# Splitting the expert layer's weight chunks on VectorE in pieces between the gates, in place of GpSimd

### Which function is being tuned?

```python
gate_base = xf @ Wg.T
up_base = xf @ Wu.T
base_out = jax.nn.silu(gate_base) * up_base @ Wd.T
expert_w = ...   # the softmax weights of the two largest of 8 router logits, else 0
def expert_step(acc, params):
    g_lora = xf @ Ag_e.T @ Bg_e.T * SCALING
    u_lora = xf @ Au_e.T @ Bu_e.T * SCALING
    h = jax.nn.silu(gate_base + g_lora) * (up_base + u_lora)
    d_delta = h @ Ad_e.T @ Bd_e.T * SCALING
    return (acc + d_delta * we[:, None], None)
```

### Which lines change?

VectorE makes the low part of chunks 3 to 10, in pieces of 512, 512 and 384 columns. The first piece is behind gate (f-2, 1), the second behind gate (f-1, 0), and the third, which counts up `ring_split`, behind gate (f-2, 2). The low part of the down weights is made in 11 pieces of 512 columns, one behind each gate from the one that follows (5, 2). GpSimd keeps chunks 0 to 2 alone.

```diff
--- before.py
+++ after.py
@@ -1786,9 +1786,36 @@
                 ins.then_inc(um_made, 1)
             um_low(2)
             um_low(3)
+            def chunk_low(f, i):
+
+                c = slice(512 * i, min(512 * (i + 1), CH))
+                dve.wait_ge(ring_high, f + 1)
+                last = dve.tensor_tensor(ring[:, f % 3, 1, c], STG[:, 2048 * (f % 2):2048 * (f % 2) + CH][:, c],
+                                         ring[:, f % 3, 0, c].bitcast(F32), ALU.subtract)
+                if i == 2:
+                    last.then_inc(ring_split, 1)
+
+            def down_low(f):
+
+                c = slice(512 * f, 512 * (f + 1))
+                dve.wait_ge(wd_high, f // 4 + 1)
+                last = dve.tensor_tensor(WDT[:, NF * 512:][:, c], WDF[:, c], WDT[:, c].bitcast(F32), ALU.subtract)
+                if f % 4 == 3 or f == NF - 1:
+                    last.then_inc(wd_split, 1)
+
             for k in range(1, len(gates)):
                 gated(k)
                 gated_low(k)
+                f, n = gates[k]
+                if n == 1 and 1 <= f < NF - 2:
+                    chunk_low(f + 2, 0)
+                if n == 0 and 1 <= f - 1 < NF - 2:
+                    chunk_low(f + 1, 1)
+                if n == 2 and 1 <= f < NF - 2:
+                    chunk_low(f + 2, 2)
+                w = k - gates.index((5, 2)) - 1
+                if 0 <= w < NF:
+                    down_low(w)
             dve.wait_ge(hs_split, len(gates))
             for n in (1, 2):
                 dve.wait_ge(*full(("z", n)))
@@ -1887,14 +1914,9 @@
                                    over(lag2[:, 1, c, :].bitcast(F32), P), ALU.mult).then_inc(lag_tiles_rest, 1)
             pool.wait_ge(agu_high, 1)
             low_rest(agu[:, 1, :], STG[:, 6144:7200], agu[:, 0, :]).then_inc(agu_split, 1)
-            for f in range(NF):
+            for f in range(3):
                 pool.wait_ge(ring_high, f + 1)
                 low_rest(ring[:, f % 3, 1, :], STG[:, 2048 * (f % 2):2048 * (f % 2) + CH], ring[:, f % 3, 0, :]).then_inc(ring_split, 1)
-                if 7 <= f < 10:
-                    j = f - 7
-                    w = slice(2048 * j, 2048 * j + 512 * min(4, NF - 4 * j))
-                    pool.wait_ge(wd_high, j + 1)
-                    low_rest(WDT[:, NF * 512:][:, w], WDF[:, w], WDT[:, w]).then_inc(wd_split, 1)
 
 
 def _constants():
```

### What did one profiled run look like?

How to read it: one execution, slowest core, us unless ns; L and a number is a source line. 1 busy time by engine, 2 the same in 40 slices (tenths; PEclk the granted TensorE clock), 3 DMA queues, 4 the chain that set the end, 5 groups by cost and what they waited for, 6 DMA issues and landing times.

```text
span 595.8 us, 7531 instructions
## 1 busy us (share of the span) xinstructions
PE 542.0 (91%) x2802; PEld 430.5 (72%) x2802; DVE 354.5 (59%) x725; ACT 270.0 (45%) x500; POOL 156.9 (26%) x182
## 2 busy tenths in 40 slices
PE   6789999989999998999999898859498999989997
PEld 3556666767788867888888786749476777767775
DVE  5486379878889975654654665871736434444410
ACT  4855303178964346543544535223216545563300
POOL 5500200220754051221121133306020242784000
PEclk9999999999999999999999999968799999999999
DMA  9430133070060305104200203001003322110000
GB/s 348 171 141 2 52 161 141 1 281 3 0 274 2 151 0 191 49 1 150 89 2 1 88 1 110 25 0 50 0 1 156 150 102 98 48 50 1 1 36 36
DMA packets 7380, 47.08 MB, mean 79 GB/s; under 512 B 816, under 2 KB 1072, under 8 KB 4272
## 3 DMA queue, kind: packets, MB, share of 16 engines
q1 hardware_dynamic: 7344, 46.59, 20.7%
HBM read 45.54 MB, written 1.05 MB: 78 GB/s over the span
## 4 chain that ended last, share of the span: by engine, by line
PE 60%; DVE 21%; ACT 11%; issue 4%; POOL 3%; DMA 1%; SPq 0%; DVEq 0%; ACTq 0%
PE bank L460 12%; PE bank L462 11%; PE bank L461 11%; PE bank L542 4%; DVE STG L1756 2%; PE bank L970 2%; PE bank L968 2%; PE bank L969 2%; PE bank L471 2%; PE bank L786 2%; PE bank L710 1%; PE bank L689 1%; PE bank L749 1%; POOL STG L1845 1%; PE bank L532 1%
## 5 line engine op out<-in xcount | busy, mean ns | idle before, releaser
L1877 POOL TENSOR_SCALAR PW<-PW,CONST 128x256 f32<-128x256 f32 x64 | 30.0, 482 | 122.8 <-DVE CONST L1667 112.7
L1816 POOL TENSOR_TENSOR RING<-STG,RING 128x512 fp32r<-128x512 f32 (+1 forms) x33 | 39.5, 1227 | 77.3 <-ACT RING L1253 77.3
L1316 DVE TENSOR_TENSOR PTW<-bank,PTW 128x512 fp32r<-128x512 f32 x32 | 22.1, 690 | 47.0 <-ACT PTW L1013 47.0
L1756 DVE TENSOR_TENSOR STG<-STG,bank 128x512 f32<-128x512 f32 x33 | 22.5, 683 | 36.2 <-ACT STG L1281 36.0
L1226 ACT ACTIVATE PW<-bank,CONST 128x256 f32<-128x256 f32 x32 | 15.2, 475 | 56.1 <-DVE CONST L1659 56.0
L460 PE MATMUL bank<-XT,RING 128*128 128x512 f32 x88 | 35.3, 402 | 4.8 <-POOL RING L1816 2.9
L1845 POOL TENSOR_SCALAR STG<-STG,CONST 128x512 f32<-128x512 f32 x24 | 19.2, 819 | 76.3 <-DVE CONST L1486 76.3
L461 PE MATMUL bank<-XT,RING 128*128 128x512 f32 x88 | 34.3, 390 | 0.0
L462 PE MATMUL bank<-XT,RING 128*128 128x512 f32 x88 | 34.3, 390 | 0.0
L661 PE MATMUL bank<-FCT,XT 128*128 128x512 f32 x128 | 30.6, 393 | 1.9 <-DVE XT L1316 1.9
L460 PE MATMUL bank<-WO,CC 128*128 128x512 f32 x64 | 27.1, 423 | 4.8 <-DVE CC L1316 2.5
(11 more groups left out here) (305 smaller groups left out, 1563.6 us busy)
## 6 DMA issues: line engine op xcount, KB each, us to landing
STG<-in_queries SPq DMA_DIRECT2D x4, 2176.0 KB, 8.5
STG<-in_mlp SPq DMA_DIRECT2D x11, 704.0 KB, 4.1
STG<-in_values SPq DMA_DIRECT2D x4, 1280.0 KB, 6.8
STG<-in_fc SPq DMA_DIRECT2D x4, 1024.0 KB, 5.8
STG<-in_pj SPq DMA_DIRECT2D x4, 1024.0 KB, 5.0
STG<-in_fold_qk SPq DMA_DIRECT2D x1, 2048.0 KB, 11.7
STG<-in_fold_vo SPq DMA_DIRECT2D x1, 2048.0 KB, 7.6
WDF<-in_wd SPq DMA_DIRECT2D x2, 1024.0 KB, 6.9
```

The source lines that it names most:

```text
L1316: dve.tensor_tensor(dst, psum(x)[:, :] if src is None else src, high.bitcast(F32), ALU.subtract).then_inc(*freed(x))
L1756: dve.tensor_tensor(hh[k % 2], sg[k % 2], bank[bank_of[x] + 1][:, :], ALU.mult).then_inc(*freed(x))
L1816: last = pool.tensor_tensor(dst[:, s], raw[:, s], high[:, s].bitcast(F32), ALU.subtract)
L1877: last = pool.tensor_scalar(pw[:, b % 4, i, :], pw[:, b % 4, i, :], mxs[:, u + 4 + i:u + 5 + i], 1.0, ALU.mult, ALU.mult)
```

### How long did it take before?

| | us |
|---|---|
| median of 3 executions | 600.25 (598.81 to 602.45) |
| the profiled execution | 597.97, span 595.8 |
| TensorE matmul busy | 542.0 (91%) |
| VectorE busy | 354.5 (59%) |
| ScalarE busy | 270.0 (45%) |
| GpSimd busy | 156.9 (26%) |
| GpSimd's subtractions in RING, 33 of them | 39.5, mean 1.227 each |
| VectorE's gate products (1756), 33 | 22.5, mean 0.683 each |
| the chain that ended last, by engine | TensorE 60%, VectorE 21%, ScalarE 11% |

### What happened to the run time?

Change in run time: +5.7%.

The kernel after the change takes 635.0 us (median of 4, 634.93 to 635.79) against 600.71 us before (598.81 to 602.45): a ratio of 1.0574, 95% interval 1.054 to 1.0609, so 34.3 us slower.

What follows compares the result with a forecast made beforehand. The prediction took TensorE to set the pace in the gated stage. Eight chunk waits (21 us) plus down-weight pieces (2 us) minus time regained (3 us) gave 20 us more, so 620.3 us, range 614 to 627.

Steps and rivals of the forecast that it cites:

- TensorE sets the pace in this stage: In the gated stage before the change, TensorE is busy 9.86 of 10 us in a plain stretch.
- the split would stop it at the first base product of each of eight chunks: Chunks four to eleven: TensorE's first base matmul waits for the last piece, late behind the gate; 8 x 2.6 = 21 us.
- 2.6 us more per chunk: First base matmul starts near 504.33 instead of 501.72, after second piece, product, cast, low half, last piece and hand-overs.
- the first piece falls into idle time: On VectorE, the first piece fits the idle 3.6 us ahead of the base gate and costs nothing.
- three down-weight pieces cost 2 us: Three down-weight pieces on VectorE stand ahead of the same product: 3 x 0.69 = 2 us more.
- the sum: Gated stage: 21 us of chunk waits plus 2 for down weights minus 3 regained gives 20 us more.
- about 3 us come back: Where GpSimd also splits down weights, TensorE loses 2.6 us; that mostly returns, with a little later on.
- The other side of the forecast: Last piece hidden in VectorE's idle time before its matmul: only the 3 us gain stays, 597 us; chance of faster 0.03.
- the strongest case that it named: Strongest way to the other side: last piece runs early in VectorE's idle time, 597 us; chance of faster 0.03.
- The forecast 20 us: Whole kernel: predicted net slowdown, 21 + 2 - 3 = 20 us, so 620.3 us.

### Why was the prediction wrong?

The main cause of the 34.3 us: the low part of each chunk's last 384 columns was placed on VectorE behind the gate that comes right ahead of the chunk's first matmul. That made eight waits of TensorE, and each was followed by a stretch at half clock. With the same work on VectorE but all pieces early, the kernel took 599.9 us, as before the change (599.8). With the waits kept and filled with matmuls that nothing uses, it took 620.0 us, with the clock at 1.00 through the whole stage. So some 20 us are the waits and some 15 us the clock. With only those last 384 columns in the late place it took 626.0 us, so they alone cost 26 of the 34 us.

Point by point:

- That TensorE sets the pace in this stage, and that the split would stop it at the first base product of each of eight chunks: this held. The forecast was 2.6 us more per chunk; in the first five chunks TensorE's weight load was idle for 3.06 us against 0.56, so 2.5.
- That the first piece falls into idle time: held, it ends before the base gate's SiLU. VectorE's idle time there, ahead of the base gate's product, was 3.64 us in the kernel before:

```profile
498.84 0.69 DVE L1756 TENSOR_TENSOR STG<-STG,bank 128x512 f32<-128x512 f32 x1 [3.64 <-ACT STG L1281]
```

  With all three pieces there, the wait shrank to 0.48 us in the first five chunks, so the idle time had room for the whole chunk. The second and third piece didn't need a place of their own.
- That three down-weight pieces cost 2 us: as waits this held. TensorE was idle 0.6 us longer in each of three chunks (3.66 against 3.06), 1.8 us, and with the down weights back on GpSimd the idle time fell by 1.8 us. The time fell by 7.8 us (627.2 against 635.0), as the mean clock was higher too, 0.951 to 0.962 against 0.946 to 0.949: the sum had the same term missing here.
- That about 3 us come back, since GpSimd no longer delays the chunks when it splits the down weights: held. In the kernel before, TensorE was idle for 2.60, 1.07 and 1.25 us at the three chunks in question and not for 0.56, 3.2 us in all, and no such delay is left after the change. The idle time agrees: it rose by 18.8 us, and 8 x 2.5 + 1.8 - 3.2 = 18.6. The other side of the forecast, 597 us if the last piece ran in VectorE's idle time, wasn't reached when this was run (599.9): in those three chunks the down-weight pieces still stood ahead of the product, and TensorE was idle for 1.42 us each time.
- The step that failed: the sum priced each matmul at the pace of the trace before, where the clock stood at 1.00 through the whole stage. It had no term for a change of clock, and the strongest case that it named was on the fast side. The forecast 20 us come near the 18.8 us of waits. The missing term is 14.2 us: the same 620 matmuls were busy 158.5 us and not 144.3. The clock fell to half, 1.2 GHz of 2.4, at each of the eight waits, by one-microsecond windows between 1.2 us before TensorE started again and 0.7 us after, and a matmul then started every 0.43 us and not every 0.23. This is shown and not only argued: 11 matmuls in each wait held the clock at 1.00 in the whole stage, though the next chunk's DMA load and VectorE's pieces stood at the same places.

The Trainium skill (TensorE: Matmul & The Clock Gate, "Part 1: The HAM clock gate") says that a monitor sets the clock by how busy TensorE has been recently, with half and full rate as its two states. By that rule the trace agrees: full level in the filled waits, half after the empty ones.

The forecast 620.3 us (range 614 to 627) with the 14.2 us of slower matmuls on top is 634.5 us; 635.0 was measured. That this fits within half a microsecond is in part chance: the waits were 1.2 us below the forecast 20, and the stage became 33.0 us longer where the medians differ by 34.3.

### What carries over to other kernels?

Before you spread work over an engine's gaps, write down for each piece which wait needs it next and what stands ahead of it in that engine's queue: the count that TensorE waited for came with the last piece, and that piece stood behind three dependent steps. A single gap of 3.6 us already had room for the whole 1.76 us. And when a sum adds waits of some microseconds to a TensorE that had none, give it a second term for the clock: here eight waits that added 18.8 us cost 14.2 us more in the matmuls behind them, 1.8 us each.

### What did the runs show of the hardware?

- The length of one stop doesn't tell alone whether the clock falls. With only the third piece late it fell at 5 of 5 waits in which the matmuls' idle time was 2.06 us and the weight loads' 2.46, and at the three longer ones (2.66 and 3.06). Before the change TensorE stood still once for 2.2 us in the same stage (2.60 by the weight loads), between 521 and 524 us, and kept its full level:

```profile
521.00:522.00 1.00, 0.49 (x3) 0.07 (x1) 1.00 (x2) 0.00 (x0) 1.00 (x1) 1.00 0.00 0
522.00:523.00 1.00, 0.00 (x0) 0.00 (x0) 0.25 (x2) 0.90 (x2) 1.00 (x2) 1.00 0.00 0
523.00:524.00 1.00, 0.31 (x1) 0.30 (x2) 1.00 (x1) 1.00 (x1) 0.55 (x1) 1.00 0.00 0
```

  What else decides was not tried.
- Matmuls whose result nothing uses gained 15 us (635.0 to 620.0), as they held the clock.
- VectorE's low half of the gates took up to 1.47 us while GpSimd split beside it before the change, and 0.69 us with GpSimd at rest. The Trainium skill (GPSIMD Engine Reference, "1. Specifications") says that the two share SBUF interfaces and contend when VectorE reads two SBUF inputs, as this operation does; the trace agrees. The kernel with all pieces early, and GpSimd at rest, was still no faster than before (599.9 against 599.8 us): at the last three chunks TensorE was idle for 2.60, 1.07 and 1.25 us before and for 1.42 us each time then, as the down-weight pieces had taken the place of GpSimd's delay.
